# Gate logits as split fp32r products with padded 128-column weights, in place of fp32 products in four column groups

**Profiler page.** One profiled execution on the slowest core, in us unless ns is written; L12 is line 12 of the kernel. 1 busy time (PEld: TensorE's weight loads), 2 busy tenths in 40 slices (PEclk: granted clock), 3 DMA queues, 4 the chain that ended last, 5 costly groups with the idle time before them and its releaser, 6 DMA issues.

```text
span 555.4 us, 11126 instructions
## 1 busy us (share of the span) xinstructions
PE 538.7 (97%) x3090; PEld 436.7 (79%) x3091; DVE 412.7 (74%) x906; ACT 336.2 (61%) x669; POOL 197.7 (36%) x194
## 2 busy tenths in 40 slices
PE   7989999999999999999999999999999999999997
PEld 5546776777888878999999888888898888897553
DVE  4799995595979948676779696775766665667997
ACT  4779573745337845677778676765766666663210
POOL 2110000000000044565667575676556655532000
PEclk9999999999999999999999999999999999999999
DMA  8930102006000037978798788687798777899997
GB/s 311 358 110 28 41 36 76 2 1 228 1 1 1 1 90 214 369 248 267 262 317 249 266 262 261 210 297 258 234 328 257 243 238 241 268 317 370 413 414 301
DMA packets 56393, 116.48 MB, mean 210 GB/s; under 512 B 5493, under 2 KB 24054, under 8 KB 55926
## 3 DMA queue, kind: packets, MB, share of 16 engines
q1 hardware_dynamic: 43200, 72.97, 39.6%
q0 software_dynamic: 12960, 42.48, 21.4%
q10 hardware_dynamic: 150, 0.07, 0.0%
HBM read 85.87 MB, written 29.62 MB: 208 GB/s over the span
## 4 chain that ended last, share of the span: by engine, by line
PE 73%; DVE 10%; ACT 5%; issue 4%; another core or an unknown queue 3%; DMA 1%; ACTq 1%; DVEq 0%; POOLq 0%
PE D L1801 32%; PE U L1801 31%; PE T L2162 4%; PE D L2181 2%; PE T L1801 2%; ACT xgT_hi L914 1%; DVE X L1126 1%; DVE bst L1085 1%; DVE xgT_lo L1560 1%; DVE bst L1131 1%; DVE PS L1108 1%; DVE PS L1114 1%; ACT erel L919 1%; DMA xg<-h_rows,idx_g 1%
## 5 line engine op out<-in xcount | busy, mean ns | idle before, releaser
L621 POOL DMA_INDIRECT y_rows<-yb,idx_s x81 | 95.5, 1179 | 89.0 <-ACT yb L931 62.7
L614 POOL DMA_INDIRECT xg<-h_rows,idx_g x81 | 89.8, 1108 | 103.9 <-DVE tab L1529 73.0
L1560 DVE TENSOR_TENSOR xgT_lo<-T,xgT_hi 128x512 fp32r<-128x512 f32 x81 | 55.8, 689 | 39.8 <-ACT xgT_hi L914 33.8
L931 ACT ACTIVATE yb<-D 128x512 f32<-128x512 f32 x81 | 48.8, 602 | 46.7 <-PE D L1801 37.6
L1801 PE MATMUL U<-wu_hi,xgT_hi 128*128 x324 | 59.2, 304 | 3.8 <-DVE xgT_lo L1560 3.4
L1565 DVE SCALAR_TENSOR_TENSOR eact<-U,erel 128x256 f32<-128x256 f32 x81 | 33.9, 419 | 32.7 <-issue 16.8
L1801 PE MATMUL D<-wd_hi,eaT_hi 128*128 x162 | 57.4, 435 | 0.8 <-DVE eaT_lo L1570 0.8
L919 ACT ACTIVATE erel<-U 128x256 f32<-128x256 f32 x81 | 31.0, 383 | 38.3 <-remote 19.1
L914 ACT ACTIVATE xgT_hi<-T 128x512 fp32r<-128x512 f32 x81 | 48.6, 600 | 6.1 <-issue 3.4
L1801 PE MATMUL U<-wu_lo,xgT_hi 128*128 x324 | 51.9, 282 | 0.0
L1801 PE MATMUL U<-wu_hi,xgT_lo 128*128 x324 | 51.9, 282 | 0.0
(11 more groups left out here) (261 smaller groups left out, 1140.6 us busy)
## 6 DMA issues: line engine op xcount, KB each, us to landing
wu<-in_L_ffn_Wu SPq DMA_DIRECT2D x32, 512.0 KB
wd<-in_L_ffn_Wd SPq DMA_DIRECT2D x32, 512.0 KB
yg<-y_rows SPq DMA_DIRECT2D x18, 512.0 KB, 11.2
out<-X SPq DMA_DIRECT2D x16, 256.0 KB, 6.0
X<-in_x SPq DMA_DIRECT2D x3, 1024.0 KB, 11.5
h_rows<-HR SPq DMA_DIRECT2D x3, 1024.0 KB, 4.3
yg<-y_rows SPq DMA_DIRECT2D x3, 1024.0 KB, 11.8
wsu<-in_L_ffn_Wsu SPq DMA_DIRECT2D x2, 1024.0 KB, 8.6
```

The lines of the kernel that those rows point to most:

```text
L614: pool.indirect_dma_start(out=xg[:, u, :], out_offset=None, in_=h_dram[:, :], in_offset=bass.IndirectOffsetOnAxis(ap=idx_g[:, t:t + 1], ax ...
L621: pool.indirect_dma_start(out=y_dram[:, :], in_=yb[:, u, :], in_offset=None, out_offset=bass.IndirectOffsetOnAxis(ap=idx_s[:, t:t + 1], ax ...
L931: ac.activation(yb[:, t % UNROLL, :], D[2 + t % 2][:, :], ACT.Copy)\
L1560: ve.tensor_tensor(xgT_lo[:, t % 2, :, :], T[t % 2][:, :].rearrange("p (h n) -> p h n", h=HB), xgT_hi[:, t % 2, :, :].bitcast(f32), ALU.su ...
```

**Timings so far.**

| quantity | before |
|---|---|
| time, median of 3 | 557.28 us (555.49 to 557.33) |
| profiled execution: its own time | 557.28 us |
| profiled execution: span | 555.4 us |
| TensorE busy (PE) | 538.7 us (97%) |
| VectorE busy (DVE) | 412.7 us (74%) |
| ScalarE busy (ACT) | 336.2 us (61%) |
| GpSimd busy (POOL) | 197.7 us (36%) |
| chain that ended last | PE 73%, DVE 10%, ACT 5% |
| granted TensorE clock | 1.0 of full speed |

**Reference program.**

```python
# x: (4, 512, 512); E, I, SI = 32, 256, 1024; K, G, TKG = 4, 4, 2
x = x + tanh(g_xattn[0]) * xattn(layernorm(x), ctx_512, W_k, b_k, ln_gamma, ln_beta)
h = layernorm(x).reshape(-1, 512)              # 2048 tokens
logits = h @ gate_w                            # (2048, 512) @ (512, 32)
scores = sigmoid(logits)
sfc = scores + e_bias[None, :]
# ... groups of 8 experts, the best 2 of 4 groups, the best 4 experts in them
combine = zeros((T, E)).at[arange(T)[:, None], topk_idx].add(topk_w)
up = einsum('th,ehi->tei', h, Wu)
routed = einsum('tei,te,eih->th', relu2(up), combine, Wd)
shared = relu2(h @ Wsu) @ Wsd
x = x + tanh(g_ffn[0]) * (routed + shared)
```

**Change tried.** For batches 0 to 2 the gate is also split: ScalarE rounds it to `gate_hi`, GpSimd forms `gate_lo`, and both are padded with 96 zero columns to 128. The logits become three passes of four fp32r products of 128 columns, gathered in one sum over the whole bank. For all batches the copy to `lgT` takes only 32 rows, the transposes take 32 rows each, and VectorE copies 128 columns instead of reducing 512. The last batch keeps its four fp32 products, now gathered into the same 32 rows of the bank. On VectorE the step `scaled(1, 3)` stands further back, after `low_part(1)`.

```diff
-        lgT = sb("lgT", [P, SEQ])
+        lgT = sb("lgT", [E, SEQ])
...
-            spare = at("spare", [P, 2, HB, P], front)
+            gate_hi = at("gate_hi", [P, HB, P], front, f32r)
+            gate_lo = at("gate_lo", [P, HB, P], front, f32r)
... GpSimd
+            same = iota_f[:, E:P].unsqueeze(1).broadcast_to([P, HB, P - E])
+            for part in (gate_hi, gate_lo):
+                pool.tensor_tensor(part[:, :, E:P], same, same, ALU.subtract).then_inc(c, 1)
...
             roots(0, 3)
+            pool.wait_ge(s["act_gt"], 1)
+            pool.tensor_tensor(gate_lo[:, :, 0:E], gate[:, :, :],
+                              gate_hi[:, :, 0:E].bitcast(f32), ALU.subtract).then_inc(s["pool_gt"], 1)
             roots(1, 4)
... ScalarE
-                ac.activation(lgT[:, :], U[1][:, :], ACT.Copy).then_inc(s["act_lgT"], 1)
+                ac.activation(lgT[:, :], U[1][0:E, :], ACT.Copy).then_inc(s["act_lgT"], 1)
...
             h_t(0, 3)
+            ac.wait_ge(s["d_gate"], 16 * 2)
+            ac.activation(gate_hi[:, :, 0:E], gate[:, :, :], ACT.Copy).then_inc(s["act_gt"], 1)
             high_part(2)
... VectorE
-                parts = U[1][:, :].rearrange("p (t h e) -> p t e h", t=TPB, h=HB)
-                ve.tensor_reduce(LG[:, b * TPB:(b + 1) * TPB, :], parts, AX.X, ALU.add).then_inc(s["dve_lg"], 1)
+                ve.tensor_copy(LG2[:, b * TPB * E:(b + 1) * TPB * E], U[1][:, 0:TPB * E]).then_inc(s["dve_lg"], 1)
...
             low_weights(3)
-            scaled(1, 3)
             low_part(0)
...
             low_part(1)
+            scaled(1, 3)
             added(1, 2)
... TensorE
-                def product(h, rows, start=True, stop=True):
-
-                    return mm(U[1][h * E:(h + 1) * E, :].rearrange("p (t n) -> p t n", n=P), gate[:, h, :], rows,
-                              start, stop)
-
                 if b == N_BATCH - 1:
                     pe.wait_ge(s["act_tT"], TPB)
                     pe.wait_ge(s["dve_lg"], b)
                     for h in range(HB):
-                        i_ = product(h, HR[:, :, h * P:(h + 1) * P])
+                        i_ = mm(U[1][0:E, :].rearrange("p (t n) -> p t n", n=P), gate[:, h, :],
+                                HR[:, :, h * P:(h + 1) * P], h == 0, h == HB - 1)
                     i_.then_inc(s["pe_lgT"], 1)
                     return
                 pe.wait_ge(s["act_hT"], TPB * b + TPB)
                 if b == 0:
-                    pe.wait_ge(s["d_gate"], 16 * 2)
+                    pe.wait_ge(s["pool_gt"], 1)
...
-                for part in (hT_hi, hT_lo):
-                    rows_of = part[:, b % 2, :, :].bitcast(f32).rearrange("p h (t n) -> p h t n", n=P)
+                gates, hs = (gate_hi, gate_lo), (hT_hi, hT_lo)
+                for a, b_ in ((0, 0), (1, 0), (0, 1)):
                     for h in range(HB):
-                        i_ = product(h, rows_of[:, h, :, :], part is hT_hi, part is hT_lo)
+                        i_ = mm(U[1][:, :], gates[a][:, h, :], hs[b_][:, b % 2, h, :], a == b_ == 0 and h == 0,
+                                b_ == 1 and h == HB - 1)
                 i_.then_inc(s["pe_lgT"], 1)
...
-                    i_ = pe.transpose(U[1][:, it * P:(it + 1) * P], lgT[:, it * P:(it + 1) * P], ident[:, :])
+                    i_ = pe.transpose(U[1][:, it * E:(it + 1) * E], lgT[:, it * P:(it + 1) * P], ident[0:E, 0:E])
```

More of the change, by code:

```diff
@@ L302, in block_kernel @@
         names = """d_x00 d_small d_gate d_tanh d_wk d_bk d_h d_out
-            pool_c pool_r dve_c dve_wh pe_bk pe_g act_bk act_th
+            pool_c pool_r pool_gt dve_c dve_wh pe_bk pe_g act_bk act_th
             dve_v dve_u dve_z dve_e dve_x1 dve_h dve_ws dve_lo dve_sh dve_hT dve_lg dve_ch
             dve_M dve_tab dve_sel dve_tabT dve_idx dve_eact dve_xl dve_el dve_wu dve_wd dve_cmb
-            act_c act_ctxT act_kvT act_kv act_pT act_mean act_outT act_ss act_sim act_e act_r act_hT act_lgT act_ws act_sq act_sc
+            act_c act_ctxT act_kvT act_kv act_pT act_mean act_outT act_ss act_sim act_e act_r act_hT act_lgT act_gt act_ws act_sq act_sc
             act_xT act_er act_eT act_y act_wu act_wd
@@ L1194, in _ @@
             x_part(1, 1)
-            ve.wait_ge(s["pool_c"], 20)
+            ve.wait_ge(s["pool_c"], 22)
             scaled(0, 0)
@@ L2111, in _ @@
             down_shared(13)
-            pe.wait_ge(s["pool_c"], 20)
+            pe.wait_ge(s["pool_c"], 22)
             pe.wait_ge(s["dve_c"], 2)
```

**Estimate beforehand.** TensorE, busy 122.93 of 123.00 us from 74 to 197 us, was taken as the bound, so added work lengthens the end: 2 x 0.85 + 2.4 - 0.6 + 0.3 = +3.8 us, giving 561.0 us, range 558.7 to 562.8.

**Outcome.** Run time went up by 0.57%.

| quantity | before | after |
|---|---|---|
| median of 20 runs | 556.09 us (551.37 to 558.83) | 559.44 us (554.53 to 564.52) |
| ratio after to before | | 1.0057, 95% interval 1.0037 to 1.0078 |
| span of the profiled execution | 555.4 us | 550.4 us |

The change costs 3.35 us in the medians. The interval of the ratio takes in 1.005, so on which side of half a per cent the change lies isn't settled. The forecast was 561.0 us (558.7 to 562.8) and slower. So the two spans must not be subtracted; the traces have to be compared stage by stage.

A forecast was written before the change was run, and what follows sets the result against it.

The forecast's parts named there:

- The main cause: Last batch's logits on TensorE: four fp32 products writing the same 32 bank rows can't run side by side, +2.2 to 2.5 us.
- The twelve fp32r products of batches 1 and 2: Gate logits on TensorE: twelve fp32r products take 2.72 us against 1.87 us for the old form, +0.85 us per batch.
- the early stretch: Before 73.86 us, VectorE setting the pace: batch 0's longer logits partly come through as batch 1's later scaling frees its bank, +0.3 us.
- the narrow transposes: Logit transposes on TensorE: they move less than the old four, which cost 0.44 us; -0.2 us for each of three.
- The way to the other side: Early stretch 1 us sooner, last batch's products still overlapping: TensorE adds 1.7 - 0.6 us, 557.4 us; within 0.5% given 0.29.

**Why the forecast came out, and which of its steps failed.**

- **The main cause was named and shown: the last batch's four products lost their overlap.** Forecast: +2.2 to 2.5 us, because four fp32 products into the same 32 rows of the bank can't run side by side. Measured: the same eight instructions hold TensorE for 3.55 us instead of 1.00 us, and 2.54 us of it reaches the chain. With this batch alone put back into four column groups, the full TensorE stretch from batch 3's context transposes to the end of routing fell from 127.79 to 125.13 us, and the kernel took 553.29 us instead of 556.58 us (both with a mask on two register waits of the expert stage). The rest up to the 2.66 us of the stretch is the transposes.
- **The twelve fp32r products of batches 1 and 2.** Forecast: +0.85 us for each, 1.70 us in all, from 2.72 us for twelve full-rate products against 1.87 us for the grouped form. Measured in the chain: +0.92 us in batch 1 for the logits themselves (from 78.87 to 80.73 us before, from 77.88 to 80.66 us after) and +0.78 us in batch 2 together with the down product behind, 1.70 us in all. The eight transposes behind batch 1's logits give back 0.15 us of it. The forecast read the old form from its own row alone. The work behind it was slower too, 1.03 us instead of 0.87 us for those transposes and 2.99 us instead of 2.72 us for that down product. In batch 2 the logits' own row grew by 1.04 us, so there the +0.85 us came near the measured +0.78 us by two errors that offset each other. With these batches put back into four column groups the stretch was 1.78 us shorter, which is 1.70 - 0.15 us and 0.12 and 0.13 us for two groups of transposes. The total didn't follow, 556.48 us instead of 556.58 us: the front part was only 0.47 us shorter, because the gains in the early stretch and at the first gather, told below, went too. The width of the products plays no part: without the 96 zero columns the stretch stayed at 127.79 us.
- **Failed step: the narrow transposes.** The forecast took off 0.2 us for each of three groups, as "the narrow transposes move less". Measured, each of the three places is 0.12 to 0.13 us longer from transposes to the end of the next product, +0.4 us instead of -0.6 us. By the starts in the timeline the four narrow transposes hold TensorE for 0.36 us and the full ones for 0.35 us, and the narrow ones start 0.09 to 0.10 us later behind the product ahead of them. In the last batch's group their first weight load starts with the first of them, where that of the full ones started 0.23 us ahead. The Trainium skill, "TensorEngine Tiling (Array Packing)", Key Properties, says "Changing tiling mode (not just tile) drains the TensorE". The loss ahead of the narrow transposes agrees with it, but that a drain is its cause isn't shown. Twelve products of 32 columns in place of 128, whose shape changes too, did not lengthen the stretch at all (127.79 us), so there this cost doesn't show.
- **Failed step: the early stretch.** Forecast: +0.3 us, because the scaling that moved frees a bank 1 us later. Measured: 0.45 us shorter. VectorE's step that gathers batch 0's logits is on the chain, and it fell from 0.59 to 0.19 us. With the form of before back in batches 0 to 2 the stretch was 47.47 us, with that of the change 47.07 us. The bank did come free 0.9 us later, and after the change the chain runs through it: TensorE waited 0.34 us for it at 57 us and never again before the context transposes. But with the scaling put back TensorE waited 0.50 us for VectorE just ahead of those transposes, and the stretch was 47.14 us. The two paths are nearly of one length, so the later bank cost nothing.
- **Missing term: the first gather.** From the end of routing to the first transpose of gathered rows it is 5.83 us after and 6.49 us before. All three profiles with the grouped form in batches 0 to 2 have 6.49 to 6.77 us, all five without it 5.83 to 5.90 us. It gave back 0.66 us. Why is not shown.
- **The sum.** Forecast 1.70 + 2.4 - 0.6 + 0.3 = +3.8 us. Measured 1.70 + 2.54 + 0.38 - 0.15 = 4.47 us in the full stretch, then -0.45 us early and -0.66 us at the gather: +3.36 us, against +3.35 us in the medians. Two misses of sign and one missing term nearly cancelled: -0.6 and +0.3 us were forecast for what was +0.38, -0.15, -0.45 and -0.66 us. So the closeness of the total is in part luck. The forecast of 561.0 us started from 557.28 us, the median of three runs; over 20 runs before is at 556.09 us, and that is 1.2 of the 1.6 us between 561.0 and 559.44 us.
- **How firm the total is.** In the front part, from the first reciprocal of batch 0 to the first transpose of gathered rows, the four profiled kernels that have the logits of the change in all batches took 180.69 to 180.79 us, and the two that have those of before 177.33 and 177.50 us. But the total also holds the expert stage, which varied by up to 9.7 us between profiles. With a mask on two register waits of that stage added, the change measured 556.58 us on a chip where before took 555.72 us (ratio 1.0003, 0.9968 to 1.0037), no slowdown. On another chip, with the mask on both sides, the change without its zero columns took 552.07 us against 548.49 us. What makes the expert stage differ stays open.
- **The way to the other side didn't occur.** It needed the last batch's four products to overlap still; they ran one after another, 3.55 us for eight instructions or 0.44 us for each.

**What to carry to other kernels.**

Here narrow products that sit in different column groups of the array ran side by side (1.00 us for eight instructions); gathering them into the same rows of the bank made each pay its 512 moving columns in full (3.55 us), and a product cost the same with 32 weight columns as with 128. Where TensorE is full, count the passes of moving columns that can't overlap, and read a change of shape from the start of the work ahead to the end of the work behind, not from its own row alone. Where single executions scatter by more than the effect, compare stretches between fixed marks of the trace rather than spans.

**What was not expected of the hardware.**

- Zero columns in the weights cost nothing here: a product of 512 moving columns took 396 ns with 32 weight columns and 397 ns with 128; the load took 108 and 188 ns, hidden in both cases.
- Four transposes of a quarter of the rows and a quarter of the columns were no shorter by their starts, 0.36 us instead of 0.35 us, and started 0.09 to 0.10 us later behind the product ahead.
- Products in four column groups made the full-width work right behind them longer: eight transposes took 1.03 us instead of 0.87 us, a down product 2.99 us instead of 2.72 us.
- The first gather landed 3.60 to 3.67 us after its issue in five profiles and 4.26 to 4.53 us in three, in step with a part of the program that had ended some 80 us earlier; the cause is open.
- The expert stage, with the same work and the clock at its full level, varied from 279.2 to 288.9 us, along with 2.4 to 25.1 us of ScalarE's waits for an unnamed queue. The profiled execution of the kernel with the slower median was thereby 5 us shorter than that of the one with the faster median.
